# New instruction lists for a two-layer cross-attention kernel, with 45 zero matmuls in place of 46

**Trace summary.** How to read it: one execution, slowest core, us unless ns; L and a number is a source line. 1 busy time by engine, 2 the same in 40 slices (tenths; PEclk the granted TensorE clock), 3 DMA queues, 4 the chain that set the end, 5 groups by cost and what they waited for, 6 DMA issues and landing times.

```text
span 115.5 us, 2835 instructions; the slowest of 8 cores (115.0 to 115.5 us)
## 1 busy us (share of the span) xinstructions
PE 100.9 (87%) x874; PEld 67.2 (58%) x874; DVE 85.1 (74%) x261; ACT 86.3 (75%) x187; POOL 68.6 (59%) x128
## 2 busy tenths in 40 slices
PE   5978796998788799989898999989998999999691
PEld 2344343465344365647467896467866777869490
DVE  5678989999999989999988794914864668464211
ACT  2323698989989799988999987599289748795460
POOL 7540086889898988888888786353037041561300
PEclk9999999999999999999999999999999999999999
DMA  1539885000000000000000000000000000000100
GB/s 49 138 111 105 143 278 168 8 0 3 0 3 0 6 0 0 0 0 6 3 0 0 0 9 0 0 0 6 0 0 0 6 0 0 3 6 0 45 21 25
DMA packets 3660, 3.29 MB, mean 28 GB/s; under 512 B 523, under 2 KB 2879, under 8 KB 3647
## 3 DMA queue, kind: packets, MB, share of 16 engines
q1 hardware_dynamic: 3215, 2.85, 10.9%
q10 hardware_dynamic: 432, 0.28, 0.8%
HBM read 2.86 MB, written 0.26 MB: 27 GB/s over the span
## 4 chain that ended last, share of the span: by engine, by line
PE 49%; POOL 28%; issue 10%; ACT 7%; DVE 3%; POOLq 0%; ACTq 0%; DVEq 0%
POOL z_top L972 15%; POOL half_sums L965 9%; PE probsT L1425 7%; PE prelude L1532 7%; PE scores_or_hidden L1511 6%; PE probsT L1452 5%; PE scores_or_hidden L1394 5%; PE out L1490 4%; POOL rstd L936 3%; PE scores_or_hidden L1407 2%; PE prelude L1347 2%; POOL x L944 2%; PE scores_or_hidden L1513 2%; PE prelude L1359 2%; ACT exp L1263 2%
## 5 line engine op out<-in xcount | busy, mean ns | idle before, releaser
L965 POOL TENSOR_TENSOR half_sums<-exp 128x312 f32<-128x312 f32 (+1 forms) x24 | 23.6, 984 | 14.9 <-ACT exp L1263 14.5
L972 POOL TENSOR_SCALAR z_top<-exp,inv_sums_dw 128x128 f16<-128x128 f32 (+1 forms) x56 | 21.8, 390 | 4.4
L936 POOL TENSOR_TENSOR rstd<-mean_var,minus_half 128x1 f32<-128x1 f32 (+2 forms) x17 | 10.5, 616 | 16.0 <-DVE mean_var L1031 15.6
L1270 ACT ACTIVATE z_top<-exp,inv_sums_dw 128x128 f16<-128x128 f32 (+1 forms) x56 | 16.8, 374 | 0.8 <-DVE inv_sums_dw L1112 0.7
L1083 DVE TENSOR_REDUCE neg_max<-scores_or_hidden 128x8 f16<-128x1024 f32 (+1 forms) x16 | 15.8, 994 | 0.5 <-PE scores_or_hidden L1394 0.5
L1446 PE MATMUL probsT<-zeros 128*128 128x512 bf16 x46 | 14.9, 380 | 0.6 <-DVE z_intT L1128 0.6
L1263 ACT ACTIVATE exp<-scores_or_hidden,c_scores 128x1024 f32<-128x1024 f32 (+1 forms) x16 | 15.0, 939 | 0.5 <-issue 0.3
L1215 ACT ACTIVATE normedT<-prelude,columns 128x128 f32<-128x128 f32 (+2 forms) x17 | 8.3, 488 | 7.2 <-PE prelude L1347 7.0
L1288 ACT ACTIVATE expT<-probsT 77x512 f32<-77x512 f32 x16 | 9.0, 589 | 4.9 <-PE probsT L1425 3.3
L1433 PE MATMUL probsT<-ident,z_top 128*128 128x128 f16 (+1 forms) x128 | 11.7, 220 | 0.9 <-POOL z_top L972 0.5
L1394 PE MATMUL scores_or_hidden<-k_by_head,q 32*128 32x308 f32 (+2 forms) x64 | 10.5, 402 | 1.5 <-ACT exp L1263 0.5
(11 more groups left out here) (97 smaller groups left out, 215.6 us busy)
## 6 DMA issues: line engine op xcount, KB each, us to landing
w_att<-in_w_att SPq DMA_DIRECT2D x2, 256.0 KB, 6.2
ff_w<-in_ff_w SPq DMA_DIRECT2D x1, 512.0 KB, 9.0
mlp_w<-in_mlp_w SPq DMA_DIRECT2D x2, 256.0 KB, 9.8
rows<-in_rows SPq DMA_DIRECT2D x1, 320.0 KB, 7.2
w_att<-in_w_att ACTq DMA_DIRECT2D x1, 256.0 KB, 3.4
ff_w<-in_ff_w SPq DMA_DIRECT2D x1, 256.0 KB, 10.0
context<-in_context SPq DMA_DIRECT2D x1, 154.0 KB
x<-in_x SPq DMA_DIRECT2D x2, 64.0 KB, 3.1
```

The lines of the kernel that those rows point to most:

```text
L936: pool.tensor_tensor(rstd[0:rows_, r, 0:n], mv[0:rows_, r, 0:n, 1], minus_half[0:rows_, 0:n], ALU.pow).then_inc(s_rstd, 1)
L965: pool.tensor_tensor(halves[:, u.k % 2, :, 0:ne // 2], e[:, :, 0:ne // 2], e[:, :, ne // 2:ne], ALU.add).then_inc(s_half, 1)
L972: last = pool.tensor_scalar(z[:, u.k % RING, h, 0:u.keys], E[u.layer > 0][:, u.k % RING, h, 0:u.keys], rr[:, u.k % 2, h:h + 1], TOP, ALU.m ...
L1270: last = act.activation(z[:, u.k % RING, h, 0:u.keys], E[u.layer > 0][:, u.k % RING, h, 0:u.keys], ACT.Copy, scale=rr[:, u.k % 2, h:h + 1] ...
```

**Starting point.**

| what | value |
|---|---|
| median of 3 runs | 117.67 us (117.59 to 117.87) |
| profiled execution, its own time | 117.39 us |
| its span on the slowest core | 115.5 us |
| busy over the span | PE 87%, DVE 74%, ACT 75%, POOL 59% |
| 20 to 40 us, busy of 20.00 us | PE 17.31, DVE 19.86, ACT 17.57, POOL 18.10 |
| 40 to 60 us, busy of 20.00 us | PE 17.68, DVE 18.36, ACT 19.07, POOL 17.61 |
| 60 to 70 us, busy of 10.00 us | PE 9.56, DVE 7.96, ACT 9.22, POOL 8.60 |
| 70 to 80, 80 to 90, 90 to 100 us, PE busy of 10.00 us each | 9.29, 9.38, 9.91 |
| zero matmuls (`keep`, and the first 14) | `keep` 46, mean 380 ns |
| chain that ended last | PE 49%, POOL 28%, issue 10%, ACT 7%, DVE 3% |

**Task.**

```python
# layer 0, on x (32, 128, 128) and the context (32, 77, 128)
h1 = ln(x); x = attn(h1, h1, ...) + x         # a1: 128 keys, q, k, v, probabilities rounded to 8 bits
h2 = ln(x); x = attn(h2, context, ...) + x    # a2: 77 keys, the same rounding
a, g = split(ln(x) @ ff_w1 + ff_b1)
x = a * gelu(g) @ ff_w2 + ff_b2 + x           # f1
# layer 1
x = x + softmax(q(ln(x)) k(ln(y)).T * SCALE) v(ln(y)) @ Wproj + bproj    # a3: 77 keys, no rounding
x = x + gelu(ln(x) @ W1 + b1) @ W2 + b2       # f2
```

**Change tried.** Only the four lists differ. The table of the jobs is the same in both kernels: f2 is done for batches 0 and 1 in one job and for batches 3 and 2 in a job of their own each, f1 for batches 2 and 3 in one. No function, tile or semaphore differs. The entries of each list are the same in number and kind except that PE's has 45 `keep` in place of 46; they stand in another order. Of some 350 changed lines these are the ones that the text speaks of:

```diff
 PE, the start
+keep 1 1 1
+T a1.1
+S 0
 keep 0
-T a1.1
-S 0 1
 proj a1.1
-keep 1 0
+S 1
+keep 1
 fold 0
 val a1.1
...
 PE, the end
 hidden f2.0.0 f2.0.1
+rT 11
+hidden f2.0.2
 pv 23
-rT 11
-hidden f2.0.2 f2.0.3
-ffout f2.0.0
+hidden f2.0.3
 projout 11
-ffout f2.0.1 f2.0.2 f2.0.3
+ffout f2.0.0 f2.0.1 f2.0.2 f2.0.3
 T f2.3
-keep 48
+keep 49
 T f2.2
-hidden f2.3.0 f2.3.1 f2.3.2 f2.3.3 f2.2.0
-ffout f2.3.0 f2.3.1 f2.3.2 f2.3.3
+hidden f2.3.0 f2.3.1 f2.3.2 f2.3.3
+ffout f2.3.0
+hidden f2.2.0
+ffout f2.3.1 f2.3.2 f2.3.3
 hidden f2.2.1 f2.2.2 f2.2.3
-keep 49
 ffout f2.2.0 f2.2.1 f2.2.2 f2.2.3
...
 DVE, the middle
-qval a1.2
-q a1.2
...
 max 8
-ri 6
-clip 4
-stats a2.1
-rr 6
-max 9
+qval a1.2
 sums 7
...
 DVE, the end
 stats f2.0
+sums 22
 normed f2.0
 oN 10
 res 10
-sums 22 23
 stats f2.3
+sums 23
 rs 11
 oN 11
...
 ACT, the end
 hT f2.0
 eT 46 47
-gelu f2.0.0
 rB 11
-gelu f2.0.1 f2.0.2 f2.0.3
+gelu f2.0.0 f2.0.1 f2.0.2 f2.0.3
...
 POOL, the start
-half 0 1 2
+half 0 1
+bias a1.0 a1.1
+half 2
 xp 0 1
 half 3
 xp 2
-bias a1.0
 half 4
-bias a1.1
-xp 3
+xp 3 4
...
 POOL, the end
-half 18 19 20 21
+half 19 20 21 22
 rstd f2.0
 bias f2.0
-half 22 23
+half 23
```

More of the change, by code:

```diff
@@ L68 @@
 val a1.0
+keep 1 1 1
+T a1.1
+S 0
 keep 0
-T a1.1
-S 0 1
 proj a1.1
-keep 1 0
+S 1
+keep 1
 fold 0
 val a1.1
+fold 1
 T a1.2
-fold 1
-keep 0
+keep 1
 S 2
@@ L81 @@
 fold 2
+val a1.2
 S 3
 keep 0
-val a1.2
+T c2
 keep 0
-T c2
-keep 0 1
+pT 0
 fold 3
-pT 0 1
-keep 2
-S 4
-proj c2
-S 5
-pT 2 3
-fold 4
+proj c2
+pT 1
+S 4
+keep 3
+pT 2
+keep 5
+pT 3
+pv 0
+keep 4
+fold 4
+S 5
 val c2
-keep 5 5
-pv 0 1
-S 6
[L100 to L105, removed]
+pv 1
+keep 4
+fold 5
+projout 0
+keep 4
+pT 4 5
+S 6
+pT 6 7
+keep 8 9 8
 pv 2
-pT 7
 fold 6
-keep 8 8
+pT 8
 S 7
-pv 3
-T a2.0
-pT 8
+pT 9
+T a2.0
+pv 3
 keep 10
+proj a2.0
 projout 1
[L116 to L119, removed]
 fold 7
+keep 10 10
 T c3
+pT 10 11
 S 8
-pT 10 11
+proj c3
 S 9
+keep 12
+val c3
 fold 8
[L126 to L130, removed]
+pv 4 5
+pT 12
+T a2.1
+pT 13
+projout 2
 fold 9
-T a2.1
-keep 13
-projout 2
 proj a2.1
[L136 to L139, removed]
+keep 15 14
+S 10
+pT 14 15
+keep 17
+pv 6
 fold 10
+keep 17 16 17
 T a2.2
-pv 6 7
+S 11
+pv 7
+proj a2.2
 pT 16
-proj a2.2
-projout 3
 fold 11
 pT 17
-keep 18 18 19
+projout 3
 S 12
+keep 18
 pT 18 19
-pv 8
-S 13
-keep 20
+keep 21
+S 13
+pv 8
 fold 12
-pT 20
-keep 22
+keep 20 21
 T a2.3
 pv 9
+pT 20
+proj a2.3
 pT 21
-proj a2.3
+projout 4
 fold 13
[L162 to L165, removed]
+S 14
+keep 22 23
 pT 22 23
+keep 25
 pv 10
 fold 14
-keep 24 25
+keep 24
 T f1.0
+S 15
 pT 24
@@ L174 @@
 fold 15
-hidden f1.0.0
+hidden f1.0.0 f1.0.1
 projout 5
-hidden f1.0.1
+hidden f1.0.2
 pv 12
-hidden f1.0.2 f1.0.3
+hidden f1.0.3
+pT 26
 ffout f1.0.0
-pT 26
-ffout f1.0.1
 pT 27
-ffout f1.0.2 f1.0.3
-pT 28 29
+ffout f1.0.1 f1.0.2 f1.0.3
+pT 28
 T f1.1
+pT 29
 pv 13
-hidden f1.1.0 f1.1.1
-projout 6
-hidden f1.1.2 f1.1.3
+hidden f1.1.0 f1.1.1 f1.1.2 f1.1.3
 pT 30
@@ L193 @@
 pT 31
+projout 6
 ffout f1.1.1 f1.1.2 f1.1.3
@@ L206 @@
 fold 16
-keep 32 33 33
+keep 33 32 32
 fold 17
@@ L215 @@
 ffout f1.2.1 f1.2.2 f1.2.3
-pT 34
+pT 34 35
 fold 18
 rT 8
-pT 35
 S 19
@@ L222 @@
 T a3.2
-fold 19
 pT 36
 proj a3.2
+fold 19
 pT 37
 S 20
-pT 38 39
+pT 38
+projout 8
 fold 20
-projout 8
-rT 9
+pT 39
 S 21 22
@@ L235 @@
 pT 41
+fold 22
+rT 9
 pv 19
 S 23
-fold 22
 pT 42
@@ L242 @@
 fold 23
+pT 44
 rT 10
-pT 44
 pv 21
@@ L250 @@
 hidden f2.0.0 f2.0.1
+rT 11
+hidden f2.0.2
 pv 23
-rT 11
-hidden f2.0.2 f2.0.3
-ffout f2.0.0
+hidden f2.0.3
 projout 11
-ffout f2.0.1 f2.0.2 f2.0.3
+ffout f2.0.0 f2.0.1 f2.0.2 f2.0.3
 T f2.3
-keep 48
+keep 49
 T f2.2
-hidden f2.3.0 f2.3.1 f2.3.2 f2.3.3 f2.2.0
-ffout f2.3.0 f2.3.1 f2.3.2 f2.3.3
+hidden f2.3.0 f2.3.1 f2.3.2 f2.3.3
+ffout f2.3.0
+hidden f2.2.0
+ffout f2.3.1 f2.3.2 f2.3.3
 hidden f2.2.1 f2.2.2 f2.2.3
-keep 49
 ffout f2.2.0 f2.2.1 f2.2.2 f2.2.3"""
-VECTOR_ORDER = """stats a1.0
+VECTOR_ORDER = """stats a1.0 a1.1
 normed a1.0
-stats a1.1 a1.2
 const 0
 normed a1.1
+stats a1.2
 keys a1.0
@@ L275 @@
 max 0 1
+keys a1.1
 q a1.1
-keys a1.1
 qval a1.1
@@ L281 @@
 ri 0
-keys a1.2
+q a1.2
+rr 0
 sums 1
-rr 0
+xd 0
 ri 1
 max 3
-xd 0
 rr 1
-qval a1.2
-q a1.2
+keys a1.2
 sums 2
-clip 0
 xd 1
 ri 2
+clip 0
 max 4
@@ L300 @@
 ri 3
+rr 3
 xd 2
-rr 3
 sums 4
 xd 3
+ri 4
 res 0
-ri 4
+rr 4
 stats a2.0
+xd 4
 clip 2
-rr 4
 max 6
@@ L312 @@
 normed a2.0
-xd 4
 sums 5
+ri 5
 max 7
-ri 5
 rr 5
@@ L319 @@
 xd 5
+sums 6
 q a2.0
+ri 6
 res 1
-sums 6
+rr 6
+stats a2.1
+clip 4
 max 8
-ri 6
-clip 4
-stats a2.1
-rr 6
-max 9
+qval a1.2
 sums 7
-normed a2.1
 xd 6
 ri 7
+normed a2.1
 rr 7
+max 9
+xd 7
 sums 8
+res 2
 ri 8
-rr 8
[L337 to L340, removed]
+stats a2.2
+q a2.1
+rr 8
 clip 6
 max 10
+sums 9
+xd 8
+ri 9
 normed a2.2
-sums 9
+rr 9
 qval c2
-ri 9
-rr 9
 max 11
+sums 10
 xd 9
-sums 10
-res 3
 ri 10
@@ L354 @@
 rr 10
+res 3
 clip 8
@@ L357 @@
 max 12
+sums 11
+normed a2.3
+ri 11
 xd 10
-normed a2.3
-sums 11
-ri 11
+rr 11
 max 13
-rr 11
-clip 10
+xd 11
 sums 12
+res 4
 q a2.3
 ri 12
-res 4
+stats f1.0
 rr 12
-xd 11
-stats f1.0
+clip 10
 max 14
-sums 13
 normed f1.0
 xd 12
+sums 13
 ri 13
@@ L378 @@
 max 15
+sums 14
+xd 13
 clip 12
-xd 13
 res 5
-sums 14
 stats f1.1
@@ L385 @@
 rr 14
-gate f1.0.0 f1.0.1
+gate f1.0.0 f1.0.1 f1.0.2 f1.0.3
+normed f1.1
 xd 14
-gate f1.0.2 f1.0.3
-normed f1.1
 ffres f1.0
@@ L394 @@
 rr 15
-normed a3.0
 xd 15
 clip 14
+normed a3.0
 gate f1.1.0 f1.1.1 f1.1.2 f1.1.3
@@ L407 @@
 gate f1.2.0 f1.2.1 f1.2.2 f1.2.3
+max 18
 sums 16 17
 rs 8
-max 18
 ffres f1.2
@@ L413 @@
 normed a3.2
+oN 8
 max 19
-oN 8
-sums 18 19
+sums 18
 max 20
+sums 19
 rs 9
+max 21 22
 res 8
[L420 to L423, removed]
+sums 20 21
+rs 10
 oN 9
-rs 10
 max 23
@@ L431 @@
 res 10
-sums 22 23
 stats f2.3
+sums 23
 rs 11
 oN 11
+res 11
 normed f2.3
-res 11
 stats f2.2
@@ L461 @@
 exp 4
-xa 2
+yv c2
 oT 0
-yv c2
-xa 3
+xa 2 3
 exp 5
@@ L476 @@
 flip 5
-exp 8
 y c3
@@ L480 @@
 yv c3
+exp 8
 oT 2
@@ L489 @@
 hT a2.2
+xa 9
 oT 3
-xa 9
 y a2.2
@@ L499 @@
 y a2.3
+xa 11
 exp 13
-xa 11 12
+xa 12
 flip 11
@@ L511 @@
 hT f1.1
-oT 6
-xa 15
-gelu f1.1.0 f1.1.1 f1.1.2 f1.1.3
+xa 15
+gelu f1.1.0 f1.1.1
+oT 6
+gelu f1.1.2 f1.1.3
 flip 15
@@ L523 @@
 exp 17
+gelu f1.2.0 f1.2.1
 eT 32
-gelu f1.2.0 f1.2.1 f1.2.2 f1.2.3
-eT 33 34
+gelu f1.2.2 f1.2.3
+eT 33 34 35
 rB 8
-eT 35
 exp 18
 hT a3.2
+y a3.2
 exp 19
-y a3.2
-eT 36 37 38
+eT 36 37
 exp 20
-eT 39
+eT 38 39
 exp 21
 rB 9
-eT 40 41
 exp 22
-eT 42 43
+eT 40 41 42 43
+rB 10
 exp 23
-rB 10
 eT 44 45
@@ L556 @@
 xp 2
-bias a1.0
 half 4
-bias a1.1
-xp 3
+xp 3 4
 rstd a2.0
 half 5
-xp 4
 rstd c3
@@ L566 @@
 xp 5
-bias a1.2 a2.0
+bias a1.2
 half 7
 rstd a2.1
+xp 6
+bias a2.0
 half 8
-xp 6 7
+xp 7
+half 9
 rstd a2.2
-half 9
 xp 8
-bias a2.1
 half 10
 xp 9
+bias a2.1
 half 11
@@ L582 @@
 xp 11
+rstd f1.0
 half 13
-rstd f1.0
+xp 12
 bias a2.2
-xp 12
-bias a2.3
 half 14
-bias f1.0
 xp 13
+bias a2.3 f1.0
 rstd f1.1
@@ L593 @@
 half 15
+bias f1.1
 rstd a3.0
-bias f1.1
 xp 15
@@ L598 @@
 rstd a3.1 f1.2
-bias a3.0
+bias a3.0 a3.1
 half 16
-bias a3.1 f1.2
+bias f1.2
 half 17
 rstd a3.2
+half 18
 bias a3.2
-half 18 19 20 21
+half 19 20 21 22
 rstd f2.0
 bias f2.0
-half 22 23
+half 23
 rstd f2.3
```

**After the run.** Change in run time: -0.52%.

The changed kernel takes 117.20 us (median of 6 runs, 116.66 to 117.45), the kernel before 117.77 us on the same chip (6 runs, 117.59 to 118.00). The ratio is 0.9948, with a 95% interval of 0.9929 to 0.9968: 0.52% faster. A ratio here is taken from the single fast runs and can differ by about 0.1% from the quotient of the two medians. The profiled execution of the changed kernel took 117.28 us.

The account below looks back on a forecast made before the run. No single engine bounds the whole: POOL's chain from 20 to 60 us with DVE nearly full, then PE from 60 us, and a plain chain at the end. 117.67 - 0.4 - 0.3 = 117.0 us, range 116.2 to 118.0 (8 in 10).

Parts of the forecast that it names:

- the two bias additions that POOL does earlier: On POOL, two a1 additions of 0.46 us each move from 25.90 us into a 0.85 us wait: 0.4 us gained.
- new orders that misfit: In DVE's full stretch, new orders can misfit by as much as the late table load would cost.
- the zero matmul ahead of the last products: On PE at 111.69 us, dropping the 0.38 us matmul brings the last addition from 113.00 to about 112.7: 0.3 gained.
- The rival: Gelu's table load late behind `rB 11`, ending about 105.8: some 0.7 us late, 118.0 us; slower by over 0.3%: 0.19.

**Why the prediction came out right in its time and wrong in both terms.**

**The main cause.** The change is 0.52% faster (117.20 us against 117.77, ratio 0.9948, interval 0.9929 to 0.9968) because of two additions of bias rows on POOL, 0.46 us each. They moved out of a stretch in which POOL bounds the chain into a pause of 0.85 us in which it waits for an exponential. With those two put back and all else as changed, the kernel took 117.78 us, as before the change: the whole gain hangs on them. On cores whose first exponential began at the same time the difference at the last addition is 0.68 of the 0.92 us that the two take. The rest of the new order gives and takes about as much: with the two put back the third layer still began 0.23 us earlier than before the change, and the work from there to the last addition took 0.2 to 0.3 us longer.

**But the move alone does not do it.** In the old lists, with nothing else changed, it took 120.45 us, 2.3% more. DVE spread the keys of two batches in just that pause, and beside POOL's work its four instructions took 2.56 us in place of 1.14; PE waited for 2.16 us and its granted clock then averaged 0.66 over 5 us. With the keys moved as well it took 117.70, 0.14% faster than before. The new POOL and DVE lists up to the third layer, with the old PE and ACT lists, took 118.96, and the new PE and ACT lists with the old POOL and DVE lists 123.97. All four new lists up to the third layer, with the old ones behind it, took 117.05. So most of the gain came only with an order in which all four lists fit, with the two additions as the piece that it can't do without; three new lists with one old one were not run, and which other entries the fit needs stays open.

**Step by step.**

- The prediction put 0.4 us on the two bias additions that POOL does earlier, since DVE, busy for 19.86 of 20 us, would take half of what POOL gains. The mechanism was right, the size was not. The two additions passed on 0.68 of their 0.92 us; what DVE took is a wait of 0.25 us ahead of POOL's divisions, not half. What else was reordered ahead of the third layer brought 0.23 us up to there, and the prediction had nothing for it. All four new lists up to the third layer, with the old ones behind it, brought 0.79 us on a core that began at the same time. What DVE did besides is to make the move dangerous, by the keys that it spread in that pause; the prediction had only a last sentence on new orders that misfit.
- The prediction gave 0.3 us to the zero matmul ahead of the last products. That step failed. Taken out alone, it changed 117.82 to 117.85 us (ratio 1.0003, interval 0.9990 to 1.0016). The products need the last gelu, and the last addition comes 1.72 us behind the start of the last four gelus with the zero matmul or without it. The prediction had the two facts, the gelus' end at 112.42 and the addition at 113.00, and took half of the 0.58 us between them for something that PE's queue had caused; it was the path itself.
- The end was to gain and loses: from the third layer's first exponential to the last addition the changed kernel takes 0.24 us more than the kernel before. With the old lists from the third layer on that is 0.09, so 0.15 us are the new end's. Which entry costs it wasn't tested.
- The rival, a table load of 1.28 us that would start late behind the turned sums, did not come about, for the reason given: the sums came 2 us earlier (101.46 against 103.43), about 0.9 of it because the third layer began that much earlier, and the load started at 102.09 against 102.00. The 118.0 us that the prediction gave this way also left out its own 0.4 us at the front.
- 0.4 + 0.3 and 0.8 - 0.2 give nearly the same sum. That the time was met is luck: a gain at the front that was put too low and one at the end that wasn't there made up for each other.

**What to carry to other kernels.**

Look for pauses of an engine on the chain, and for work that needs nothing but to be done some time; then look at what the other engines do in that pause. For POOL and DVE this means every instruction that runs beside the moved one: room on one engine is not room on both. A filler ahead of an instruction costs nothing if that instruction waits for another engine anyway; read the distance from the releaser, here gelu to addition, and not the filler's length. And an order that fits is fitted as a whole: here each half of it was worse than none.

**What the runs showed of the hardware.**

- A DVE instruction that waits for POOL shows as busy, not idle: a key instruction of 0.35 us took 1.35 us beside half sums of 1.32 us, in a stretch that the profile gives as DVE 5.00 of 5.00 us busy.
- It seems to go the other way as well, between cores whose instructions start only 0.01 us apart. In the changed kernel the normalisation of the context on DVE is 1.20 us long on core 2 and 1.10 on core 5, and POOL's four divisions beside it take 1.87 us on core 2 and 2.14 on core 5. What is behind them on POOL starts 0.28 us later, and from there core 5 keeps a delay of 0.2 us up to its last addition (112.07 us against 111.85, with the same start).

POOL's timeline of the changed kernel on core 5:

```profile
34.24 2.14 POOL L979 TENSOR_SCALAR z_top<-exp,inv_sums_dw 128x128 f16<-128x128 f32 x4
36.46 0.72 POOL L951 TENSOR_TENSOR x<-x,rows 128x256 f32<-128x256 f32 x1
```

and on core 2:

```profile
34.23 1.87 POOL L979 TENSOR_SCALAR z_top<-exp,inv_sums_dw 128x128 f16<-128x128 f32 x4
36.18 0.72 POOL L951 TENSOR_TENSOR x<-x,rows 128x256 f32<-128x256 f32 x1
```

The divisions come first, the bias addition of batches 2 and 3 right behind them. On core 0 the same happens ten microseconds later, with three divisions that take 1.80 us, and 1.46 on core 2:

```profile
44.88 1.80 POOL L979 TENSOR_SCALAR z_top<-exp,inv_sums_dw 128x77 f16<-128x77 f32 x3
```

```profile
44.87 1.46 POOL L979 TENSOR_SCALAR z_top<-exp,inv_sums_dw 128x77 f16<-128x77 f32 x3
```

Core 0 ends 0.36 us behind core 2. So a core can give back more than half of what the change gains. Cores of the kernel before that began alike ended within 0.14 us of each other.

- The slowest of eight cores is chosen by its start as much as by the kernel. First exponentials began 1.0 us apart in one execution, more than the whole change is worth. The first rows had landed by 4.43 us on all cores, where DVE's statistics of them begin; the spread came with the 14 zero matmuls at the head of PE's list, 4.57 us long on core 2 and 6.15 on core 3. Whether fewer of them would help wasn't tested.
